# A Mamba and expert layer: the chunk in two channel halves, with C products on GpSimd and B products on ScalarE

### What does this kernel compute?

```python
xn = layernorm(x)
# Mamba
xc, z = split((xn @ fc1_w.T + fc1_b) @ in_proj_w.T)         # 512 channels each
u  = silu(sum(xc shifted by w * conv_w[:, w] for 4 taps) + conv_b)
dt_low, B, C = split(u @ x_proj_w.T, [16, 16, 16])
dt = softplus(dt_low @ dt_proj_w.T + dt_proj_b)
for t:                                                      # 16 states per channel
    h   = exp(dt[t] * A) * h + (dt[t] * u[t]) * B[t]
    y_t = sum over states of h * C[t]
attn = ((y + u * D) * silu(z)) @ out_proj_w.T @ fc2_w.T + fc2_b
# experts: 8, the best two of softmax(xn @ Wg + bg), their gates scaled to sum 1
ffn = sum over the two of gate * (xn @ We[e] + be[e])
out = x + attn + ffn
```

### Which lines change?

A chunk is worked in two halves of 256 channels: 16 states of the first half, then 16 of the second, in units of two steps. All B products are on ScalarE (128x256 each) and all C products on GpSimd (128x512, six buffers); PE turns and sums every product in two PSUM banks, some steps late, and no state is turned any more. The convolution is one ScalarE pass and three DVE taps that read PSUM directly, and the first three columns of a chunk are mended by small GpSimd additions. Softplus takes its input from PSUM. The delta matmul runs in F32R on three packed groups of rows. All expert sums are on DVE, with the residual loaded straight into acc. Four PSUM banks serve all jobs in one order with a fixed bank for each.

```diff
+TURN_LAG = (7, 7, 6, 6) + (5,) * 28
+X_BANKS, JOB_BANKS = 2, 4
+PROD_SLOTS = 6
+H_SLOTS = 4
...
-        xb = sb("xb", [P, 2, TB, DI])
+        xb = sb("xb", [P, 2, TB, HD])
-        h = sb("h", [P, 2, DT, CT])
+        h = sb("h", [P, H_SLOTS, HK, CT])
-        c_wide = sb("c_wide", [P, 2, CB, CT - C0])
-        prod = sb("prod", [P, 2, DT // 2, CT - C0])
+        c_wide = sb("c_wide", [P, 4, CT])
+        prod = sb("prod", [P, PROD_SLOTS, CT])
...
 # GpSimd
+            def multiply_c(ck, i):
+                m, kk = i // HK, i % HK
+                pool.wait_ge(scan_done, ck.count(STEPS, i + 1))
...
+                wait(pool, prod_turned, ck.count(STEPS, unit_before(PROD_SLOT, i) + 1))
+                pool.tensor_tensor(prod[:, PROD_SLOT[i], :], h[:, m % H_SLOTS, kk, :], c_wide[:, m % 4, :],
+                                   ALU.mult).then_inc(prod_ready, 1)
...
 # ScalarE
+                        act.activation(u[:, f.part, k, :], bank[:], ACT.Identity,
+                                       scale=cw[:, k, HIST:HIST + 1], bias=ub[:, 0, k:k + 1]).then_inc(xc_ready, 1)
...
+                        act.activation(dt[:, f.part, k, :], bank[:], ACT.Exp, bias=b_dt[:, k:k + 1]).then_inc(v_ready, 1)
...
+            def scale_b(ck, m, t):
+                half, n = m // NSTATE, m % NSTATE
...
+                if t == 0:
+                    wait(act, x_filled, ck.count(STEPS, HK * (m - 1)))
+                act.activation(xb[:, m % 2, t, :], duT[:, t, half * HD:(half + 1) * HD], ACT.Identity,
+                               scale=bc[:, ck.part, t, n:n + 1]).then_inc(xb_ready, 1)
...
+                    m, j = q // HK + 1, q % HK
                     if has_steps:
                         decay(ck, q)
+                        if m < UNITS:
+                            scale_b(ck, m, 2 * j)
+                            scale_b(ck, m, 2 * j + 1)
...
 # DVE
+            def tap(f, k, i):
...
+                dve.scalar_tensor_tensor(u[:, f.part, k, back:CT], bank[:, 0:CT - back], cw[:, k, w:w + 1],
+                                         u[:, f.part, k, back:CT], ALU.mult, ALU.add).then_inc(conv_chain, 1)
...
-            def add_y(ck, n, t):
...
 # PE
-                    last = mm(bank[:], w_dt[:, k * P:(k + 1) * P], xdT[0:R, :], 0, 1)
+                    last = mm(bank[:], w_dt[0:XR, k * P:(k + 1) * P], xdR[0:XR, :], 0, 1)
...
             def turn_x(ck, q):
+                m, kk = q // HK, q % HK
+                if kk == 0:
+                    pe.wait_ge(xb_ready, ck.count(TB * UNITS, TB * (m + 1)))
+                wait(pe, scan_done, ck.count(STEPS, unit_before(X_SLOT, q) + 1))
                 for t in range(TB):
+                    last = pe.transpose(ps_x[X_SLOT[q]][:, t * P:(t + 1) * P], xb[:, m % 2, t, kk * P:(kk + 1) * P], ident[:])
                 last.then_inc(x_filled, 1)
-            def turn_h(ck, n, t):
...
+            def turn_prod(ck, i):
+                half, at = i // (STEPS // 2), i % (STEPS // 2)
+                pe.wait_ge(prod_ready, ck.count(STEPS, i + 1))
...
+                for t in range(TB):
+                    col = t % 2 * HD + i % HK * P
+                    last = pe.matmul(ps_a[t // 2][:, col:col + P], prod[:, PROD_SLOT[i], t * P:(t + 1) * P], ident[:],
+                                     start=at == 0 and t % 2 == 0, stop=at == STEPS // 2 - 1 and t % 2 == 1,
+                                     is_transpose=True, skip_group_check=True)
...
+                for i in range(STEPS):
+                    at = i + TURN_LAG[i % (STEPS // 2)]
+                    if at == q and has_steps:
+                        turn_prod(ck, i)
+                    if at == q + STEPS and follows(ck, has_back, has_steps):
+                        turn_prod(b, i)
```

More of the change, by code:

```diff
@@ L46 @@
[L46 to L65, removed]
+LN_CAP = 2.0 ** 60
@@ L66 @@
+Q_ACC = (38, 6)
+Q_GATE_Y = (3, 5, 12, 13)
+Q_EDGE = (8, 9, 10, 11, 12)
+Q_EDGE_ADD = 22
+Q_SILU = 27
+Q_TOP2 = tuple(range(37, 50))
+Q_E2 = 52
+Q_SHARE = (53, 54, 55, 56, 57, 58)
+Q_STATS = (39, 40, 41, 42)
+Q_AGGR = 47
 Q_NORM = 52
-Q_XB0 = 60
+Q_LOAD_X, Q_STORE_C, Q_LOAD_RES = 6, 38, 53
 XNT, LOGIT, LOGIT_TURN, XC, XDBL, BC, DELTA, DUT = "xnT", "logit", "logit_turn", "xc", "xd", "bc", "dt", "duT"
 GT, YG, OUT, Z, MOE = "gT", "yg", "out", "z", "moe"
[L73 to L78, removed]
@@ L315, in turn_xd, with turn_xbc @@
         def turn_xd(pe, bank):
+            for i, g in product(range(DT), range(3)):
+                at = i * XR + g * 32
+                last = pe.transpose(bank[:, at:at + 32], s_xp[0:32, i * P:(i + 1) * P], ident[0:32, 0:32])
+            return last
+        def turn_xbc(pe, bank):
             for i in range(DT):
-                last = pe.transpose(bank[:, i * XD:(i + 1) * XD], s_xp[:, i * P:(i + 1) * P], ident[0:XD, 0:XD])
+                last = pe.transpose(bank[:, i * 32:(i + 1) * 32], s_xp[BC0:BC0 + 32, i * P:(i + 1) * P],
+                                    ident[BC0:BC0 + 32, BC0:BC0 + 32])
             return last
@@ L361, in mamba_moe_kernel, with moe_added_at, front_count, bank_of @@
         N_LN = 2 * TB
[L362 to L378, removed]
+        N_ADD = 2 * len(Q_MOE)
+        N_CONV = DT * HIST
+        N_EDGE = len(Q_EDGE) + 1
         N_NORM = 4 + TB
         N_GATE = len(Q_TOP2) + len(Q_SHARE)
+        def moe_added_at(ck, i, j):
+            return moe_added, ck.count(N_ADD, 2 * i + j + 1)
         def side_count(ck, job):
[L384 to L393, removed]
+            filled = len([other for other in SIDE[:SIDE_AT[job] + 1] if side_ran(ck, other)])
+            return filled if ck.is_int() and ck.index == 0 else ck.count(NS, filled - NB)
+        def front_count(f, job):
+            return f.count(NF, FRONT_AT[job] + 1)
+        def bank_of(job):
+            return ps_j[BANK[job]]
         def front_taken(f, job):
@@ L433, in side_ran, with bank_before, unit_before @@
             return 0 < c.index <= CHUNKS if job in BACK_PLACES else 0 <= c.index < CHUNKS
+        def bank_before(ck, job):
+            users = BANK_JOBS[BANK[job]]
+            for back in range(1, 2 * len(users) + 1):
+                at = users.index(job) - back
+                c, other = ck.step(at // len(users)), users[at % len(users)]
+                if front_ran(c) if other in FRONT_PLACES else side_ran(c, other):
+                    return front_taken(c.step(1), other) if other in FRONT_PLACES else side_taken(c, other)
+            return None
+        def unit_before(slots, i):
+            at = i - 1
+            while slots[at % STEPS] != slots[i]:
+                at -= 1
+            return at
+        PROD_SLOT = [i % PROD_SLOTS for i in range(STEPS)]
+        X_SLOT = [q % X_BANKS for q in range(STEPS)]
         def slot_before(ck):
@@ new lines, in steps @@
+            def steps(ck, has_back=True, has_front=True, has_norm=True, has_steps=True):
+                f, b, g = ck.step(1), ck.step(-1), ck.step(2)
+                for q in range(STEPS):
+                    if has_norm and q == Q_LOAD_X:
+                        load_x(g)
+                    if has_back:
+                        for t in range(TB):
+                            if q == Q_OUT[t][-1] + 2:
+                                store(b, t)
+                    if has_front and q == Q_STORE_C:
+                        store_c(f)
+                    if has_front and q == Q_LOAD_RES:
+                        load_residual(f)
+                    if q % 2 == 1:
+                        m = (q + 5) // 2
+                        if m < UNITS and has_steps:
+                            load_c(ck, m)
+                        if m >= UNITS and has_front:
+                            load_c(f, m - UNITS)
@@ L560, in _ @@
+            load_x(Chunk(0, 0))
+            sp.wait_ge(consts_set, N_MEMSETS)
+            for dst, src in loads:
+                sp.dma_start(dst, src, allow_slow_non_contiguous=True).then_inc(w_loaded, 16)
+            _, behind_last = around(steps)
+            over_chunks(sp, lambda: steps(Chunk(-1, 1), has_back=False, has_steps=False), steps, behind_last)
             for t in range(TB):
@@ L685, in steps, with save_state @@
+            def save_state(ck, pair):
+                n, half = 2 * pair % NSTATE, 2 * pair // NSTATE
+                at = 2 * pair % H_SLOTS
+                pool.wait_ge(scan_done, ck.count(STEPS, 4 * (pair + 1)))
+                apart(pool, passed)
+                pool.tensor_copy(state[:, slot_after(ck), n:n + 2, half * HK:(half + 1) * HK],
+                                 h[:, at:at + 2, :, CT - 1]).then_inc(state_saved, 1)
             def steps(ck, has_back=True, has_front=True, has_norm=True, has_steps=True):
@@ L801, in front @@
                         bank = take(f, (DELTA, k))
                         if k == 0:
[L804 to L807 removed]
+                            wait(act, dA_ready, f.count(STEPS, -STEPS))
```

(81 more changed lines are left out.)

736 lines of the change are left out of this document (282 added, 454 removed).

### Where does the old version spend its time?

How to read it: one execution, slowest core, us unless ns; L and a number is a source line. 1 busy time by engine, 2 the same in 40 slices (tenths; PEclk the granted TensorE clock), 3 DMA queues, 4 the chain that set the end, 5 groups by cost and what they waited for, 6 DMA issues and landing times.

```text
span 4569.6 us, 93122 instructions
## 1 busy us (share of the span) xinstructions
PE 4006.9 (88%) x24732; PEld 3104.5 (68%) x24732; DVE 4026.3 (88%) x5415; ACT 3248.6 (71%) x5110; POOL 3376.1 (74%) x3986
## 2 busy tenths in 40 slices
PE   4888888989899888898888988888898989888888
PEld 2667666766676676666666766766676767667667
DVE  2799988899988898898989889998899998989998
ACT  3776777767777677777777776677776777766775
POOL 2778777777777787777877777876777777778775
PEclk7999999999999999999999999999999999999999
DMA  1000000000000000000000000000000000000000
GB/s 53 19 20 27 21 26 24 27 23 22 25 25 27 20 27 21 26 25 27 22 23 24 25 27 20 27 22 25 24 27 23 22 25 25 27 21 26 23 21 22
DMA packets 82126, 112.49 MB, mean 25 GB/s; under 512 B 11577, under 2 KB 48450, under 8 KB 81522
## 3 DMA queue, kind: packets, MB, share of 16 engines
q1 hardware_dynamic: 81522, 105.62, 7.6%
HBM read 88.29 MB, written 17.30 MB: 23 GB/s over the span
## 4 chain that ended last, share of the span: by engine, by line
PE 55%; DVE 21%; issue 16%; ACT 4%; DVEq 2%; POOL 0%; SPq 0%; DMA 0%; ACTq 0%; POOLq 0%
PE ps_s L1125 21%; PE ps_x L1233 12%; DVE h L1050 10%; PE ps_f L1125 7%; PE ps_h L1243 6%; PE ps_a L1254 5%; DVE yT L1066 4%; DVE acc L1036 2%; ACT dA L850 2%; PE ps_f L1183 1%; DVE dt L1003 1%; ACT L739 1%; DVE xnT L984 1%; DVE xc L995 1%; DVE wide L1015 1%
## 5 line engine op out<-in xcount | busy, mean ns | idle before, releaser
L1050 DVE TENSOR_TENSOR_SCAN h<-dA,state,ps_x 128x512 f32<-128x512 f32 x2048 | 2597.5, 1271 | 441.3 <-PE ps_x L1233 315.2
L662 POOL TENSOR_TENSOR prod<-h,c_wide 128x512 f32<-128x512 f32 x1024 | 1314.6, 1284 | 574.1 <-DVE h L1050 526.0
L850 ACT ACTIVATE dA<-dt,A 128x512 f32<-128x512 f32 x2048 | 1424.6, 713 | 17.3 <-DVE h L1050 15.4
L1233 PE MATMUL ps_x<-ident,xb 128*128 128x128 f32 x8192 | 1257.0, 276 | 133.3 <-DVE h L1050 111.2
L1233 PEld LDWEIGHTS ps_x<-ident,xb 128*128 128x128 f32 x8192 | 1000.9, 142 | 427.1 <-DVE h L1050 196.5
L1125 PE MATMUL ps_s<-w_exp,xnT 128*128 128x512 f32 x3072 | 975.7, 426 | 79.8 <-DVE acc L1036 61.5
L833 ACT ACTIVATE xb<-duT,bc 128x512 f32<-128x512 f32 x1024 | 728.7, 715 | 401.7 <-PE ps_x L1233 379.6
L651 POOL TENSOR_SCALAR xb<-duT,bc 128x512 f32<-128x512 f32 x1024 | 702.1, 693 | 214.1 <-PE ps_x L1233 184.8
L1243 PE MATMUL ps_h<-ident,h 128*128 128x128 f32 x4096 | 642.5, 280 | 178.6 <-DVE h L1050 165.1
L1125 PEld LDWEIGHTS ps_s<-w_exp,xnT 128*128 128x128 f32 x3072 | 499.9, 189 | 328.1 <-issue 170.8
L1066 DVE SCALAR_TENSOR_TENSOR yT<-ps_h,bc,yT 128x512 f32<-128x512 f32 x960 | 694.3, 723 | 0.8 <-PE ps_h L1243 0.8
(11 more groups left out here) (123 smaller groups left out, 4155.3 us busy)
## 6 DMA issues: line engine op xcount, KB each, us to landing
c_wide<-c_rows SPq DMA_DIRECT2D x256, 256.0 KB, 3.2
xin<-in_L_attn_x_dram SPq DMA_DIRECT2D x32, 512.0 KB, 3.9
out_dram<-acc SPq DMA_DIRECT2D x128, 128.0 KB, 1.7
xb<-in_L_attn_in_proj_w_dram SPq DMA_DIRECT2D x1, 1024.0 KB
yT<-in_L_ffn_We_dram SPq DMA_DIRECT2D x1, 1024.0 KB
u<-in_L_ffn_We_dram SPq DMA_DIRECT2D x1, 1024.0 KB
xb<-in_L_attn_fc_w_dram SPq DMA_DIRECT2D x2, 256.0 KB
xb<-n_L_attn_out_proj_w_dram SPq DMA_DIRECT2D x1, 512.0 KB
```

The costliest lines, as they stand in the source:

```text
L662: pool.tensor_tensor(prod[:, half, :, :], h[:, n % 2, ks, C0:CT], c_wide[:, n // CB % 2, n % CB:n % CB + 1, :].to_broadcast([P, DT // 2, C ...
L850: act.activation(dA[:, k, :], dt[:, ck.part, k, :], ACT.Exp, scale=A[:, k, n:n + 1]).then_inc(dA_ready, 1)
L1050: dve.tensor_tensor_scan(h[:, n % 2, k, :], dA[:, k, :], ps_x[q % 2][:], state[:, slot_before(ck), n, k:k + 1], ALU.mult, ALU.add).then_in ...
L1233: last = pe.transpose(ps_x[q % 2][:, t * P:(t + 1) * P], xb[:, n % 2, t, k * P:(k + 1) * P], ident[:])
```

### How fast was the old version?

| | us |
|---|---|
| median of three runs | 4584.21 |
| profiled execution, its own time | 4571.59 |
| span in the profile | 4569.6 |
| busy: DVE, PE | 4026.3, 4006.9 |
| busy: GpSimd (POOL), ScalarE (ACT) | 3376.1, 3248.6 |
| DVE: first C multiply of a chunk; copies of the history into xc | 46.5; 120.6 |
| GpSimd: B products; convolution; expert sums | 702.1; 490.7 + 98.8; 163.8 + 23.5 |
| ScalarE: taps; u times D; expert scalings; one of the two passes over dt; half of the table loads | 272.2; 92.2; 120.2; 79.8; 82.1 |
| PE: delta matmuls | 145.3 |

### Did it help?

New time over old: 0.962, so faster.

The changed kernel takes 4409.33 us (median of four runs, 4408.36 to 4412.87), beside 4585.34 us for the kernel before in the same rounds: ratio 0.962, 95% interval 0.9609 to 0.9632. It is 176 us faster, where 334 us were forecast, and the time lies 9 us above the upper end of the range.

The account below looks back on a forecast made before the run. The prediction took PE, at about 3920 us busy, as the fullest engine with the other three under it. Waits of some 8% above PE gave 4250 us, between 4130 and 4400.

Parts of the forecast that it names:

- the work of every engine: Busy sums after the change: PE about 3920 us, DVE about 3590, GpSimd about 3260, ScalarE 3400 to 3850.
- A half-width B product: On ScalarE, 4096 half-width products replace 1024 full ones at 360 to 470 ns each, adding 750 to 1200 us.
- waits of 8% above PE, where they were 14%: Time above PE's 3920 us busy was to fall from 14% to some 8%, giving 4250 us.
- the tight exchange of scan, state turn and multiply: PE turns each state, DVE multiplies it with C before PE reuses the bank; two nearly full engines wait for each other.
- 121 us of DVE work among others: The history copies on DVE, 121 us, counted among the 862 us of work the change removes there.
- The loosened exchange: PE turns products five to seven steps late from six buffers, so the mutual waits of PE and DVE go.
- The strongest way to a slower kernel: In-order ScalarE, B products at full price plus bank waits as long as its 1320 us idle: near 5000 us; slower 0.04.

### Why was the prediction half right?

The direction was right and the size was half: 4250 us was forecast, between 4130 and 4400, and 4409 us was measured. The waits of PE (TensorE), which were to shrink by some 40%, hardly changed in sum; they changed their cause. PE waits 197 us less for scans, as the change intended (276 us before, 79 after), but 304 us for ScalarE's B products, where it was 10 us. The main cause of the shortfall is ScalarE's two silu passes, which the change joined in one burst: with them left out the kernel took 276 us less. The second is a clamp of dt that comes late to ScalarE: with the job ahead of it moved the kernel took 68 us less. The largest shown source of the gain is the end of a DVE copy that stood still beside GpSimd (74 us).

**What was right: the work of every engine.** PE was forecast at 3920 us and is busy 3850; DVE 3590 and 3629; GpSimd 3260 and 3215; ScalarE 3400 to 3850 and 3715. A half-width B product, priced at 360 to 470 ns, adds 450 ns of busy time (1843.6 us for 4096).

**The step that failed: waits of 8% above PE, where they were 14%.** They stayed at 14.4%: PE idled 563 us before and 556 after, where some 330 were forecast. No measurement stood behind the 8%. The prediction took all waits for one thing, the tight exchange of scan, state turn and multiply, and had them shrink with it. Of ScalarE it asked only whether its sum stays below PE's, although that sum was to grow (3249 to 3715 us measured), and it put new waits for ScalarE at nothing. In this kernel they are stalls at fixed steps, each with its own cause, and a sum of busy times does not show them. Two of them keep the time from the forecast:

- The main one is ScalarE's silu passes and their table loads, 6.3 us in a row at step 27 of each chunk. Before the change they lay apart, at steps 32 and 39: behind the first the scans waited 2.4 us for a decay and behind the second not at all, as ScalarE was three decays ahead there, and PE's granted clock stayed at full. Now ScalarE is one decay ahead when the burst begins. The scans stop for 4.4 us, PE idles for 5.2 us, and after that its granted clock is at the lower level, for 7.5 us a chunk on average. With both passes and their loads left out, and the wait of the next point mended, the kernel took 4066 us in place of 4341, and PE's wait for B products fell from 200 to 32 us. That is 276 us, 80 more than the busy time taken from ScalarE. As this leaves out work too, it bounds what a better place for the passes could give. Parting them does not help: with the second moved seven steps back the kernel took 4432 us, 22 more than the changed kernel, as each shorter burst stops the scans and two more table loads are paid. So the joining alone is not the cause. That ScalarE, fuller by 466 us, no longer gets ahead of the scans fits both, but no run tests it by itself.
- The change brought a second wait. GpSimd's product of dt and u, at its step 46, needs a buffer that is free only when DVE has added the last output block at step 49. GpSimd works in order, so its clamp of dt, ScalarE's Ln and the next decays stand behind it. With that product moved to step 50 alone the kernel took 4341 us, 68 less, and PE's wait for B products fell from 304 to 200 us.

With that product moved and the silu passes left out, the span lies 9.4% above PE's busy time, near the 8% that was forecast.

**Where the gain of 176 us came from.** The largest part that could be isolated was in the prediction only as 121 us of DVE work among others. The kernel before copied three history columns on DVE, and at step 17 of each chunk the copy took 3.0 us instead of 0.15, ending with the third of three GpSimd instructions in a row. With that copy alone moved to ScalarE the old kernel took 4505 us, 74 less. The change takes the convolution's taps straight from PSUM and needs no such copy; its own copy of history, out of PSUM, takes 148 ns on average.

The Trainium skill states a mechanism for this ("SBUF — State Buffer", "Who interferes with whom"): VectorE and GpSimd share a port pair to SBUF, a VectorE copy can need it, and whichever comes second blocks. The trace agrees: 3.01 us beside GpSimd's run of instructions, 0.15 us where a GpSimd instruction was just ending, and no such stretch (131 to 160 ns) where the copy reads PSUM. Only the wait is longer than the Trainium skill has it: the ports are held for one instruction there, and here the copy waited through two more.

The other parts are small or not told apart. With the delta matmul put back to two passes the changed kernel took 9 us more, though at a higher granted clock (0.963 for 0.945). With DVE 146 us lighter, the old kernel without the DVE copy gained another 47 us. The first scan starts 16 us earlier, though start times of one kernel's variants differ by several us, and what follows the last scan takes 8 us longer (26.6 for 18.7). These parts need not add up, and the new wait for the clamp takes 68 us off them, so some 100 us of the gross gain (176 + 68 + 8 - 74 - 9 - 47 - 16) has no cause that was shown.

**The loosened exchange.** That products turned five to seven steps late cost no waits is right: PE waits 1.2 us for them. With products turned one step after their scan (and GpSimd's product at step 50) the kernel took 5005 us instead of 4341. PE's waits for scans did fall, by 197 us. But what that is worth in time was not shown. With the state turns one step later PE's wait for them fell from 424 to 21 us, its weight loads included, and the old kernel became 64 us slower; as DVE's busy time grew by 177 us at the same time, the price of the exchange stays open.

**The strongest way to a slower kernel** was put at ScalarE, in order and waiting for turned banks at fixed steps, near 5000 us; its own terms, 3850 us of work and 1320 of waits, add up to 5170. ScalarE was indeed where the time was lost, but through a burst of its own work and a wait for GpSimd: its B products wait 260 us for turned banks, where they waited 380 before.

### What carries over to other kernels?

Engine sums forecast the work, not the waits: list the start times of the instruction that paces the kernel, and read each long gap as a stall with a cause of its own. A change that ends one wait can pass the time on to another, so ask of every engine that it makes fuller whether it still gets ahead of those it feeds. An engine that is one step ahead of its consumer cannot hide a job of three steps, and PE pays a second time at the lower clock after it has idled. For each in-order engine check that what it waits for at step q is made no later than step q by the others, and look at minimum and maximum durations of tiny DVE operations beside a busy GpSimd: a mean hides one that takes twenty times its usual time.

### What was not expected of the hardware?

- A DVE copy of 128x3 took 152 ns at least, 164 ns at the median and 3219 ns at most. The one shown ended with the third of three GpSimd instructions in a row: it did not get in between them. At step 6, beside shorter GpSimd instructions, the same copy took about 0.5 us and ended with the first of two.
- After PE had idled 5.2 us behind ScalarE's burst, its granted clock fell from 1.00 (2.4 GHz) to means of 0.77 and 0.63 in the next two stretches of 8.6 us. Four transposes that take 0.60 us took 1.11, as at the lower level of 1.2 GHz. The Trainium skill ("TensorE: Matmul & The Clock Gate", "The HAM clock gate") names these two levels and says that idling brings the lower one; the trace agrees.
- Narrowing a DVE multiply from 512 to 16 columns took it from 723 to 207 ns, so thinning operations unloads DVE much less than the columns say.
